# Cross attention: the order in which queries, keys and x share one transposing PSUM bank

### What does this kernel compute?

```python
q = _rms_norm((draft_hidden @ Wq.T).reshape(bsz, draft_len, H, HD), q_norm_w)   # H=16 heads of HD=128
kv_in = jnp.concatenate([context_hidden, draft_hidden], axis=1)                 # 128 + 128 keys
k = _rms_norm((kv_in @ Wk.T).reshape(bsz, total_len, KVH, HD), k_norm_w)        # KVH=4
v = (kv_in @ Wv.T).reshape(bsz, total_len, KVH, HD)
q, k = _rope(q, draft_position_ids), _rope(k, full_position_ids)
scores = jnp.einsum('bhqd,bhkd->bhqk', q, k) * SCALE
attn = jnp.einsum('bhqk,bhkd->bhqd', jax.nn.softmax(scores, axis=-1), v)
return attn.reshape(bsz, draft_len, H * HD) @ Wo.T
```

### What does the change do?

TensorE transposes the queries of group j+1 near the start of step j, just behind the first transposition of the probabilities, instead of group j+2 at the end. The keys move from the start of steps 2 and 3 to the end of steps 1 and 2, the x of the next sequence from the start of step 0 to the place behind its scores. ACT copies the queries between the two halves of the Exp work, the keys at the end of steps 1 and 2 (in step 1 before the second Silu), and x behind the squares of the queries. The Square over the MLP's hidden values moves from behind the Exp of step 3 to behind the squares of the queries. No arithmetic changes.

```diff
@@ -759,21 +759,16 @@
             for j in js:
                 if there(j - 1):
                     p_transpose(m, j - 1, 0)
-
-                if front and j == 0:
-                    pe.wait_ge(s["cur_in"], at(m + 1, 0, 1))
-                    pe.wait_ge(q["T_in"], at(m, j + 1))
-                    for k in range(KT):
-                        last = pe.transpose(pH[:, k * P:(k + 1) * P], cur[:, k * P:(k + 1) * P], env.ident[:])
-                    last.then_inc(s["xT_ps"], 1)
-                keys = front and j > 1 and OTHERS[j - 2][0] == "k"
-                if keys:
-                    pe.wait_ge(kk["scaled"], at(m + 1, j - 2, 2))
-                    pe.wait_ge(q["T_in"], at(m, j + 1))
-                    for g in range(G):
-                        last = pe.transpose(pH[:, g * P:(g + 1) * P], kn[:, OTHERS[j - 2][1], g, :],
-                                            env.ident[:])
-                    last.then_inc(kk["T_ps"], 1)
+                if there(j + 1):
+                    pe.wait_ge(q["roped"], at(m, j + 1))
+                    pe.wait_ge(q["T_in"], at(m, j))
+                    if front and j == 1:
+                        pe.wait_ge(s["xT_in"], at(m + 1, 0, 1))
+                    if front and j > 1:
+                        pe.wait_ge(kk["T_in"], at(m + 1, j - 2, 2))
+                    for h in range(HG):
+                        last = pe.transpose(pH[:, h * P:(h + 1) * P], qr[:, (j + 1) % 2, h, :], env.ident[:])
+                    last.then_inc(q["T_ps"], 1)
                 if there(j + 3):
                     n, to = (j + 3) % G, side if j + 3 < G else 1 - side
                     if n == 0:
@@ -811,6 +806,12 @@
                     for b in range(2):
                         pe.wait_ge(exp_done, at(m, 2 * (j + 1) + b, 2 * G) - 2)
                         scores(n, to, b)
+                if front and j == 0:
+                    pe.wait_ge(s["cur_in"], at(m + 1, 0, 1))
+                    pe.wait_ge(q["T_in"], at(m, j + 1))
+                    for k in range(KT):
+                        last = pe.transpose(pH[:, k * P:(k + 1) * P], cur[:, k * P:(k + 1) * P], env.ident[:])
+                    last.then_inc(s["xT_ps"], 1)
                 if there(j - 2):
                     n, to = (j - 2) % G, side if j >= 2 else 1 - side
                     pe.wait_ge(a["p1_in"], at(m, j - 2))
@@ -860,6 +861,13 @@
                                          start=(h == 0), stop=(h == G * HG - 1))
                     if n == G - 1:
                         last.then_inc(s["y_ps"], 1)
+                if front and j > 0 and OTHERS[j - 1][0] == "k":
+                    pe.wait_ge(kk["scaled"], at(m + 1, j - 1, 2))
+                    pe.wait_ge(q["T_in"], at(m, j + 1))
+                    for g in range(G):
+                        last = pe.transpose(pH[:, g * P:(g + 1) * P], kn[:, OTHERS[j - 1][1], g, :],
+                                            env.ident[:])
+                    last.then_inc(kk["T_ps"], 1)
                 if end and j == 0:
                     pe.wait_ge(f["hqT_in"], now(m - 3, 0))
                     pe.wait_ge(fh["hid_done"], now(m - 3, 0, 2, 1))
@@ -880,16 +888,6 @@
                         pe.wait_ge(fh["gate_done"], now(m - 2, 0, 2, 1))
                     project(pO, [xqT[:, k * P:(k + 1) * P] for k in range(KT)], w_gate if j == 1 else w_up, HI)\
                         .then_inc(fh["gate_ps" if j == 1 else "up_ps"], 1)
-                if there(j + 2):
-                    pe.wait_ge(q["roped"], at(m, j + 2))
-                    pe.wait_ge(q["T_in"], at(m, j + 1))
-                    if front and j == 0:
-                        pe.wait_ge(s["xT_in"], at(m + 1, 0, 1))
-                    if keys:
-                        pe.wait_ge(kk["T_in"], at(m + 1, j - 2, 2))
-                    for h in range(HG):
-                        last = pe.transpose(pH[:, h * P:(h + 1) * P], qr[:, (j + 2) % 2, h, :], env.ident[:])
-                    last.then_inc(q["T_ps"], 1)
 
         env.la.left(pe)
         pe.wait_ge(env.xa_ready, 1)
@@ -913,35 +911,35 @@
         def steps(m, side, attend, front, back, mid, end, js=range(G)):
             there = presence(attend, front, back)
             for j in js:
-                if there(j):
-                    act.wait_ge(a["bias"], at(m, j))
-                    act.wait_ge(a["p1_ps"], at(m, j) - 2)
-                    for h in range(HG):
-                        last = act.activation(pr[:, j % 2, h, :], pS[h // 2][:, (h % 2) * NK:(h % 2 + 1) * NK],
-                                              ACT.Exp, bias=nb[:, j % 2, h:h + 1],
-                                              scale=rs[:, (j + 2) % G, h:h + 1],
-                                              accum_out=rsum[:, j % 2, h:h + 1])
-                        if h % 2:
-                            last.then_inc(exp_done, 1)
-                if mid and j == 3:
-                    act.wait_ge(fh["hid_done"], now(m - 2, 0, 2, 1))
-                    act.activation(hq[:], hid[:], ACT.Square, scale=1.0 / float(np.sqrt(I)), accum_out=hms[:])\
-                        .then_inc(f["squared"], 1)
-                if front and j == 0:
-                    act.wait_ge(s["xT_ps"], at(m + 1, 0, 1))
-                    act.activation(xT[:, 1 - side, :], pH[:, 0:D], ACT.Copy).then_inc(s["xT_in"], 1)
-                if front and j > 1 and OTHERS[j - 2][0] == "k":
-                    act.wait_ge(kk["T_ps"], at(m + 1, j - 2, 2))
-                    act.activation(kT[:, 1 - side, OTHERS[j - 2][1], :, :], heads(pH), ACT.Copy)\
-                        .then_inc(kk["T_in"], 1)
+                for b in range(2):
+                    if there(j):
+                        if b == 0:
+                            act.wait_ge(a["bias"], at(m, j))
+                            act.wait_ge(a["p1_ps"], at(m, j) - 2)
+                        for h in (2 * b, 2 * b + 1):
+                            last = act.activation(pr[:, j % 2, h, :], pS[b][:, (h % 2) * NK:(h % 2 + 1) * NK],
+                                                  ACT.Exp, bias=nb[:, j % 2, h:h + 1],
+                                                  scale=rs[:, (j + 2) % G, h:h + 1],
+                                                  accum_out=rsum[:, j % 2, h:h + 1])
+                        last.then_inc(exp_done, 1)
+                    if b == 0 and there(j + 1):
+                        act.wait_ge(q["T_ps"], at(m, j + 1))
+                        act.activation(qT[:, (j + 1) % 2, :, :], heads(pH), ACT.Copy).then_inc(q["T_in"], 1)
                 if there(j - 1):
                     act.wait_ge(a["p0_ps"], at(m, j - 1))
                     act.activation(pT[:, (j - 1) % 2, 0, :], pP[:, :], ACT.Copy).then_inc(a["p0_in"], 1)
                 if there(j + 3):
                     square(pJA, junk[:, 0], ms[:, (j + 1) % G, 0:HG], q["ps"], at(m, j + 3), q["squared"])
+                if mid and j == 3:
+                    act.wait_ge(fh["hid_done"], now(m - 2, 0, 2, 1))
+                    act.activation(hq[:], hid[:], ACT.Square, scale=1.0 / float(np.sqrt(I)), accum_out=hms[:])\
+                        .then_inc(f["squared"], 1)
                 if end and j == 0:
                     act.wait_ge(f["hqT_ps"], now(m - 3, 0))
                     act.activation(hqT, pJB[:, :].bitcast(BF16), ACT.Copy).then_inc(f["hqT_in"], 1)
+                if front and j == 0:
+                    act.wait_ge(s["xT_ps"], at(m + 1, 0, 1))
+                    act.activation(xT[:, 1 - side, :], pH[:, 0:D], ACT.Copy).then_inc(s["xT_in"], 1)
                 if mid and j == 1:
                     silu(m - 2, pJB, 0)
                 if there(j - 2):
@@ -959,11 +957,12 @@
                 if mid and j == 0:
                     act.wait_ge(f["xqT_ps"], now(m - 2, 0))
                     act.activation(xqT[:], pO[:, :].bitcast(BF16)[:, 0:D], ACT.Copy).then_inc(f["xqT_in"], 1)
+                if front and j > 0 and OTHERS[j - 1][0] == "k":
+                    act.wait_ge(kk["T_ps"], at(m + 1, j - 1, 2))
+                    act.activation(kT[:, 1 - side, OTHERS[j - 1][1], :, :], heads(pH), ACT.Copy)\
+                        .then_inc(kk["T_in"], 1)
                 if mid and j == 1:
                     silu(m - 2, pO, 1)
-                if there(j + 2):
-                    act.wait_ge(q["T_ps"], at(m, j + 2))
-                    act.activation(qT[:, (j + 2) % 2, :, :], heads(pH), ACT.Copy).then_inc(q["T_in"], 1)
 
         env.la.left(act)
         act.wait_ge(env.xa_ready, 1)
```

### What did one profiled run look like?

One profiled execution on the slowest core, in us unless ns is written; L12 is line 12 of the kernel. 1 busy time (PEld: TensorE's weight loads), 2 busy tenths in 40 slices (PEclk: granted clock), 3 DMA queues, 4 the chain that ended last, 5 costly groups with the idle time before them and its releaser, 6 DMA issues.

```text
span 2265.9 us, 35512 instructions
## 1 busy us (share of the span) xinstructions
PE 2043.1 (90%) x10014; PEld 1339.2 (59%) x10116; DVE 1676.3 (74%) x3833; ACT 1332.4 (59%) x5022; POOL 1258.8 (56%) x1508
## 2 busy tenths in 40 slices
PE   7889999999999997888889875999999999999996
PEld 5546665666666665555555542666666666666664
DVE  7755676676666777888887864678888888877886
ACT  3655666666666665333333315777777777777773
POOL 0153444544444532566666652676767777776775
PEclk9989999999999999999999987999999999999998
DMA  6000000000000002000000002000000000000000
GB/s 216 1 19 3 3 4 2 5 2 2 2 2 5 0 32 114 1 19 19 19 19 10 1 24 58 4 3 6 6 9 5 6 5 6 5 5 8 3 3 8
DMA packets 30093, 37.61 MB, mean 17 GB/s; under 512 B 3328, under 2 KB 24320, under 8 KB 29312
## 3 DMA queue, kind: packets, MB, share of 16 engines
q1 hardware_dynamic: 29952, 36.11, 4.8%
HBM read 34.00 MB, written 2.10 MB: 16 GB/s over the span
## 4 chain that ended last, share of the span: by engine, by line
PE 62%; DVE 16%; ACT 10%; issue 7%; POOL 4%; DMA 0%; DVEq 0%; SPq 0%; POOLq 0%; ACTq 0%
PE xa_pJB L736 5%; PE xa_pS L755 5%; PE fa_pJB L1901 5%; PE xa_pO L829 5%; PE xa_pY L859 5%; PE xa_pJA L736 4%; PE fa_pS L1920 4%; PE ssm_pX L1404 3%; PE fa_pY L1951 3%; PE fa_pO L1938 3%; PE fa_pJA L1881 3%; PE ssm_pL L1398 3%; PE fa_pH L2002 2%; DVE ssm_y L1665 2%; PE fa_pJB L1881 2%
## 5 line engine op out<-in xcount | busy, mean ns | idle before, releaser
L1346 POOL TENSOR_TENSOR ssm_y<-ssm_y,ssm_term 128x512 f32<-128x512 f32 x112 | 141.9, 1267 | 129.5 <-DVE ssm_term L1612 127.4
L1837 POOL TENSOR_TENSOR fa_rs<-fa_rs,all_minus_half 128x4 f32<-128x4 f32 x192 | 198.2, 1032 | 15.1
L2028 ACT ACTIVATE fa_qT<-fa_pH,all_fa_head_vec 128x512 f32<-128x512 f32 x128 | 99.6, 778 | 173.6 <-PE fa_pH L2002 173.6
L2037 ACT ACTIVATE fa_pS<-fa_pS,fa_nb 128x128 f32<-128x128 f32 x512 | 183.1, 393 | 6.9 <-issue 6.5
L1834 POOL TENSOR_TENSOR fa_rs<-fa_ms,all_eps5w 128x4 f32<-128x4 f32 x192 | 43.7, 228 | 242.1 <-ACT fa_q_junk L2021 132.4
L1920 PEld LDWEIGHTS fa_pS<-fa_kT,fa_qT 128*128 128x128 f32 x1024 | 124.0, 191 | 65.3 <-ACT fa_qT L2028 58.4
L1398 PE MATMUL ssm_pL<-ssm_xd,ssm_cb 128*128 128x512 f32 x224 | 122.3, 643 | 44.3 <-DVE ssm_term L1612 40.5
L1860 POOL TENSOR_TENSOR fa_cat<-fa_ov,fa_om 128x512 bf16<-128x512 f32 x128 | 153.7, 1201 | 5.3
L682 POOL TENSOR_TENSOR xa_rs<-xa_ms,all_eps 128x4 f32<-128x4 f32 (+1 forms) x65 | 13.1, 202 | 258.1 <-ACT xa_junk L904 258.1
L1920 PE MATMUL fa_pS<-fa_kT,fa_qT 128*128 128x128 f32 x1024 | 148.1, 288 | 2.8 <-ACT fa_qT L2028 0.9
L1851 POOL TENSOR_TENSOR fa_ov<-fa_ob,fa_om 128x512 f32<-128x512 bf16 x128 | 147.8, 1154 | 4.7 <-DVE fa_om L2215 4.7
(11 more groups left out here) (330 smaller groups left out, 5942.1 us busy)
## 6 DMA issues: line engine op xcount, KB each, us to landing
all_shared_weights<-in_fa_w SPq DMA_DIRECT2D x12, 512.0 KB, 3.7
fa_cat<-in_fa_wproj SPq DMA_DIRECT2D x8, 512.0 KB, 3.8
all_shared_weights<-in_xa_wq SPq DMA_DIRECT2D x1, 2048.0 KB, 13.8
xa_wo<-in_xa_wo SPq DMA_DIRECT2D x1, 2048.0 KB, 18.0
xa_ctxT<-in_ctxT SPq DMA_DIRECT2D x16, 128.0 KB, 2.1
all_shared_weights<-in_fa_wkvx SPq DMA_DIRECT2D x1, 2048.0 KB, 10.0
fa_ctxT<-in_ctxT SPq DMA_DIRECT2D x16, 128.0 KB, 2.1
out_x<-all_X SPq DMA_DIRECT2D x16, 128.0 KB, 1.7
```

Of the source, the lines that this page charges most:

```text
L1837: pool.tensor_tensor(rs[:, j % 2, cols], rs[:, j % 2, cols], env.mhalf[:, cols], ALU.pow)\
L2037: last = act.activation(four(pS[j % 2])[:, i, :], four(pS[j % 2])[:, i, :], ACT.Exp, bias=nb[:, j % 2, i:i + 1], accum_out=rsum[:, j % 2, ...
```

### What were the times without the change?

| what | value |
|---|---|
| time, median of 3 (lowest to highest) | 2268.47 us (2267.84 to 2269.28) |
| profiled execution: its time, its span | 2267.87 us, 2265.9 us |
| granted TensorE clock, mean | 0.971 of full |
| TensorE (PE) busy over the span | 2043.1 us, 90% |
| DVE, ACT, POOL busy | 1676.3 us, 1332.4 us, 1258.8 us |
| chain that ended last, share on PE, ACT, DVE | 62%, 10%, 16% |
| one copy of pH to qT by ACT (L966) | 0.60 us |
| Exp of one head (L920), start to next start | 0.54 us |
| four transpositions of one bank on PE (L747) | 0.44 us, start to next start |
| queries projected (L736, four matmuls) | 1.72 us, start to next start |

### Did it help?

Run time went down by 1.1%.

| kernel | median us | lowest to highest | ratio to before, 95% interval |
|---|---|---|---|
| before | 2268.43 | 2267.84 to 2269.28 | |
| changed | 2242.01 | 2240.89 to 2244.10 | 0.9886, 0.9871 to 0.9902 |

The change makes the program 26.4 us faster, three and a half times the forecast's 7.5 us. The profiled execution of the changed kernel took 2244.1 us, the slowest of its four, with a span of 2242.2 us against 2265.9 us.

The account below looks back on a forecast made before the run. TensorE was taken to bound the stage, so only its waits count: -1.46 - 0.26 + 1.0 = -0.7 us a sequence, -8 to -9 us over 12, with 1 to 3 us lost at the MLP. Forecast 2261 us, range 2251 to 2270 us.

Parts of the forecast that it names:

- the scores of step 3: Cross attention, step 3: TensorE's wait of 1.46 us a sequence, for keys copied behind Exp and Square, should vanish.
- the new wait of step 2: Step 2's scores: the query copy stands behind other ACT work, so TensorE waits, giving back about 1.0 us a sequence.
- that keys would cost as much as before: Keys waited about 0.41 us for the query copy; now queries wait for the key copy, again 0.3 to 0.5 us.
- the price of a wait: TensorE's removed waits were counted as 1.46 us before step 3's scores and 0.26 us before x, each sequence.
- The way to the slower side: MLP rounding or step 2's late Exp costs TensorE over 1 us more a sequence: about 2274 us; slower, chance 0.10.

### Why was the prediction right in direction and wrong in size?

The forecast was 2261 us, with a range from 2251 to 2270 us; the changed kernel took 2242.01 us against 2268.43 us.

**The main cause of the gain.** TensorE, which bounds the cross attention, stands still less for ACT's copies out of pH, the one PSUM bank that takes all its transpositions of queries, keys and x. Counted from start to start of its instructions, waits cost 3.80 us of a sequence of 47.73 us before and 1.73 us of 45.65 us after, with the same 2043 us of TensorE work over the program. The waits that went are those before the scores of step 3 (1.73 us), before the keys' two transpositions (1.20 us, of which 0.19 us came back at the queries) and before x (0.47 us). The scores of step 2 lose 1.06 us more, and the waits for two steps of the MLP change by -0.17 and +0.23 us.

**Right: the scores of step 3.** The forecast said that this wait goes, as the key copy no longer stands behind Exp and the Square over the MLP's hidden values. With the Square alone moved in the kernel before, the program took 2254.98 us and the wait fell from 1.46 to 0.42 us. In the changed kernel the Square's place no longer mattered: put back behind the Exp work, it left 2241.72 us. So the copy had been held by two things in a row, and the new order frees it of both, while moving the Square cures only the larger.

**Right: the new wait of step 2.** Forecast as 1.0 us a sequence, from key copy, Silu, table load (1.28 us) and two Exp ahead of the query copy. It measured 1.06 us, most of it in one interval (0.78 us in the idle column). The forecast had the keys' transposition of this chain in the wrong place, see below, but that did not matter here: with the keys moved to that place ACT's chain and TensorE both came 0.43 us later, and the scores of step 2 lost as much (1.22 us against 1.21).

**Wrong, the step that failed: that keys would cost as much as before.** The forecast let the queries wait 0.3 to 0.5 us for the key copy, reckoning with 0.44 us of other transpositions in between. It had overlooked that the keys' transposition stands ahead of the MLP's projection at the end of steps 1 and 2, not behind it. That projection adds 0.43 us each time, and the wait shrank to 0.07 us; this term, which the sum had at zero, was a gain of 1.01 us a sequence (1.20 us before, 0.19 us after). With the keys' transposition moved behind that projection, the queries' interval was 0.50 us too long, a sequence took 46.45 us, and the program 2250.89 us: the slip was worth 8.9 us, nearly half of the 19 us that the forecast missed.

**Mis-sized: the price of a wait.** The forecast took 1.46 us and 0.26 us from the idle column. From start to start these waits cost 1.73 us and 0.47 us, because a matmul's shown end lies 0.16 us after the moment at which the next could have started. The rest is the first instruction after the wait, which is stretched. Together this explains another 0.5 us a sequence, some 6 us.

**The way to the slower side.** It was feared that the rounding of the hidden values would hold TensorE by over 1 us a sequence. In the steady part it costs 0.23 us, 2.8 us over twelve sequences, within the 1 to 3 us allowed for. Three larger waits for it, 4.7 us in sum, stand where the stage runs out, and the kernel before has the same three. Not in the forecast at all: the keys' projection of step 1 no longer waits for the first Silu, 0.17 us a sequence or 2 us in all. By the waits in the trace the keys (12 us), the price of a wait (6 us) and this (2 us) make up the 19 us to about one.

**What stays open.** Of the 26.4 us between the medians the stage shows 23.3 us in the profiled executions, whose times are 2267.87 and 2244.1 us. The changed kernel's four runs spread over 3.2 us; the profiled one is the slowest and has the lowest mean granted clock, 0.967 against 0.969 in the others. At the stage's end it fell there, and in the profiled runs with the Square alone moved and with the keys behind the projection, but not in those of the other kernels; why is open. The moves of x and of the queries were not tried by themselves: their share is read from the waits, not from a run.

### What carries over to other kernels?

When one PSUM bank (a piece of the memory that TensorE writes its results to) is emptied by another engine, put work that doesn't need it between the write and the next write: here 0.43 us more of it turned a wait of 0.50 us into one of 0.07 us. On the emptying engine, place the copy where its input has just arrived, between pieces of long work: the same copy ahead of the Exp work instead of between its halves cost 19.7 us. When pricing a wait of TensorE, take the interval from start to start less that of the same pair without a wait, and read the place of a moved instruction in the final order of the engine, not in the diff.

### What did the runs show of the hardware that was not expected?

A wait of TensorE costs about 0.16 us more than its idle time in the trace: four transpositions are shown 0.60 us long and start 0.44 us apart, and before x the next start came 0.85 us after the last, 0.41 us too late, where the idle column had 0.26 us. What follows a wait is stretched besides. Eight matmuls of scores that waited 1.46 us took 1.82 us to the next start, where without a wait they take 1.72 us, though both their banks had long been free. In step 2 of the changed kernel they took 1.99 us. There the second of their two banks is freed by an Exp that ends at 616.11 us, while the first is being written from 615.23 us on.
